# Gated cross-attention with adapters: scores computed transposed, in groups of four heads, with fp32 operands in place of high and low parts

**Profile.** The page is one execution under the profiler, slowest core; times in us unless marked ns, Lnnn a source line. Parts: engine busy times, 40 slices in busy tenths (PEclk is TensorE's granted clock), DMA queues, the critical chain, the costliest instruction groups (busy, mean ns, idle before and its releaser), DMA issues.

```text
span 101.3 us, 1512 instructions; the slowest of 8 cores (95.8 to 101.3 us)
## 1 busy us (share of the span) xinstructions
PE 79.6 (79%) x428; PEld 57.9 (57%) x428; DVE 73.7 (73%) x229; ACT 58.2 (57%) x189; POOL 76.4 (75%) x72
## 2 busy tenths in 40 slices
PE   4930794999993896999968526978595999999990
PEld 3710683989860654868435305645363476886780
DVE  5244942968684899979999990999498969565531
ACT  1303665157999467968578882787485676243200
POOL 7023492778409999998999999999999999969200
PEclk9997558999999999999999999999999999999999
DMA  1449996599999982079973800000000000000162
GB/s 41 126 129 346 209 295 229 193 299 330 343 349 330 342 354 82 11 236 343 343 320 55 362 10 0 0 0 0 0 3 0 6 0 0 0 0 29 74 227 83
DMA packets 5352, 15.45 MB, mean 153 GB/s; under 512 B 1752, under 2 KB 2136, under 8 KB 4064
## 3 DMA queue, kind: packets, MB, share of 16 engines
q0 software_dynamic: 1184, 8.41, 24.2%
q1 hardware_dynamic: 3728, 6.89, 21.0%
q10 hardware_dynamic: 432, 0.07, 0.4%
HBM read 14.31 MB, written 1.05 MB: 152 GB/s over the span
## 4 chain that ended last, share of the span: by engine, by line
POOL 42%; DMA 22%; PE 12%; SPq 8%; DVE 7%; issue 5%; ACT 1%; DVEq 0%; POOLq 0%
POOL probs L271 15%; DMA w_spare<-in_L_ffn_W,w_index 14%; DMA ids_rows<-in_L_ffn_ids 8%; POOL x_sb L277 6%; POOL wp_l L265 5%; POOL wp_h L263 4%; PE bank L629 4%; PE bank L631 3%; PE bank L630 3%; DVE w_mixed L527 3%; POOL w_l L194 2%; DVE scores L506 2%; POOL rstd L250 2%; POOL wq_raw L243 2%; POOL xn L324 2%
## 5 line engine op out<-in xcount | busy, mean ns | idle before, releaser
L388 ACT ACTIVATE probs<-scores,neg_max 128x129 f32<-128x129 f32 x64 | 25.0, 394 | 4.6 <-DVE neg_max L506 4.6
L271 POOL TENSOR_TENSOR probs<-probs,z_inv 128x512 f32<-128x512 f32 x16 | 21.5, 1346 | 0.5 <-DVE z_inv L514 0.4
L687 PE MATMUL bank<-ident,probs 128*128 128x128 f32 x64 | 10.1, 280 | 10.2 <-POOL probs L271 10.1
L527 DVE SCALAR_TENSOR_TENSOR w_mixed<-w_spare,mix,w_mixed 128x1024 f32<-128x1024 f32 x8 | 16.6, 2080 | 1.6 <-DMA w_spare<-in_L_ffn_W,w_index 1.6
L506 DVE CUSTOM_DVE_ANT_0 scores<-bank,mask_bf 128x128 f32<-128x128 f32 x64 | 14.5, 282 | 3.0 <-PE bank L680 3.0
L687 PEld LDWEIGHTS bank<-ident,probs 128*128 128x128 f32 x64 | 7.3, 141 | 15.4 <-POOL probs L271 14.5
L397 ACT COPY probs_t<-bank 128x512 f32<-128x512 f32 x16 | 9.2, 576 | 7.2 <-PE bank L687 7.2
L388 ACT ACTIVATION_READ_ACCUMULATOR probs<-scores,neg_max 128x1 f32 x64 | 12.0, 188 | 0.0
L250 POOL TENSOR_TENSOR rstd<-var_eps,minus_half 128x1 f32<-128x1 f32 x8 | 5.6, 705 | 8.0 <-DVE var_eps L474 8.0
L636 PE MATMUL bank<-ident,xn 128*128 128x128 f32 x32 | 6.5, 352 | 4.9 <-ACT xn L363 4.3
L470 DVE BATCH_NORM_STATS2 bn<-x_sb 128x6 f32<-128x512 f32 x8 | 5.6, 694 | 5.0 <-DMA x_sb<-in_x 4.7
(11 more groups left out here) (81 smaller groups left out, 205.2 us busy)
## 6 DMA issues: line engine op xcount, KB each, us to landing
x_sb<-in_x SPq DMA_DIRECT2D x4, 256.0 KB, 7.6
wq_raw<-in_wq SPq DMA_DIRECT2D x4, 256.0 KB, 9.6
wv_raw<-in_wv SPq DMA_DIRECT2D x1, 1024.0 KB, 12.7
wp_raw<-in_wproj SPq DMA_DIRECT2D x1, 1024.0 KB, 9.7
wk_raw<-in_wk SPq DMA_DIRECT2D x1, 768.0 KB, 9.3
out<-x_sb SPq DMA_DIRECT2D x3, 256.0 KB, 2.1
ctx_t<-in_context SPq DMA_DIRECT2D x1, 256.0 KB, 9.3
wk_raw<-in_wk SPq DMA_DIRECT2D x1, 256.0 KB, 8.3
```

What stands on the lines that cost most here:

```text
L271: nc.gpsimd.tensor_tensor(probs[j % 4][:, :, 0:M], probs[j % 4][:, :, 0:M], z_inv[:, j % 4, :].unsqueeze(2).to_broadcast([P, HG, M]), ALU. ...
L388: last = nc.scalar.activation(probs[j % 4][:, h, :], scores[j % 2][:, h, :], ACT.Exp, bias=neg_max[:, j % 4, h:h + 1], scale=-1.0, accum_o ...
L527: nc.vector.scalar_tensor_tensor(out=w_mixed[:, part], in0=adapter[k][:, part], scalar=mix[:, k:k + 1], in1=w_mixed[:, part], op0=ALU.mult ...
L687: last = nc.tensor.transpose(bank[PT_BANK[j % 2]][:, h * P:h * P + P], probs[j % 4][:, h, 0:M], ident[:])
```

**Starting point.**

| | before |
|---|---|
| time, median of 3 | 102.88 us (102.16, 102.88 and 105.03) |
| span of the profiled execution, slowest core | 101.3 us (cores: 95.8 to 101.3) |
| busy: TensorE, VectorE, ScalarE, GpSimd | 79.6, 73.7, 58.2, 76.4 us |
| chain that ended last | GpSimd 42%, DMA 22%, TensorE 12%, VectorE 7% |
| DMA | 15.45 MB, mostly in the first 55 us |

**Computes.**

```python
# x (2, 2048, 512), ctx (2, 128, 512), mask (2, 2048, 128), 16 heads of 32, all fp32
def softmax1(attn):                     # one more column with score 0, dropped after the softmax
    padded = jnp.pad(attn, ((0, 0), (0, 0), (0, 0), (0, 1)))
    return jax.nn.softmax(padded, axis=-1)[..., :-1]

q = heads(layernorm(x) @ Wq); k, v = heads(ctx @ Wk), heads(ctx @ Wv)
attn = softmax1(jnp.where(mask, neg, q @ k.T * 32 ** -0.5))
x = x + tanh(g_xattn) * ((attn @ v) @ Wproj + bproj)

Wsel, bsel = W[ids], b[ids]             # 8 of 32 adapters, each 512 x 512
ffn = einsum('k,kod,bsd->bso', weights, Wsel, layernorm(x)) + einsum('k,ko->o', weights, bsel)
x = x + tanh(g_ffn) * ffn
```

**Change tried.** One [128 x 512] bank now holds a head's scores with the 128 context positions on the partitions and all 512 rows of x on the columns, so attention is four groups and four banks, and the product with v reads the exponentials as they are. The mask comes in as a matmul with a diagonal of -1e38. Each head's scores use 32 partitions of k and q (a row tile of 32 rows by 128 columns). VectorE's transposing reduction takes, in each 32x32 block, the maximum over the 32 context positions for each row of x; a transpose and a second reduction join the four blocks, VectorE spreads the result, and a matmul of ones with the negated values subtracts them in PSUM. Column sums are a matmul with ones, the extra column of the softmax a matmul of its own, and the division acts on the product with v. There are no high and low parts: q, k, projection and FFN are fp32 matmuls. All eight adapters have buffers of their own and are asked for in one go, once wv is in; VectorE mixes half of the columns of each, ScalarE scales and GpSimd adds the other half. Small inputs come in one packed array. Tiles of the FFN go transpose, move, products, one after the other. Lines that are only removed are not repeated here.

```diff
+            def add_adapter(k):
+                pool.wait_ge(scaled, k + 1)
+                if k > 1:
+                    pool.wait_ge(mixed_p, k - 1)
+                nc.gpsimd.tensor_tensor(w_mixed[:, PART_P], adapter[k][:, PART_P], w_mixed[:, PART_P],
+                                        ALU.add).then_inc(mixed_p, 1)
+            def spread_pad(g):
+                pool.wait_ge(pad_ready, g + 1)
+                if g >= 2:
+                    pool.wait_ge(z_mm, g - 1)
+                nc.gpsimd.tensor_tensor(pad_rows[g % 2][:], pad[g % 2][:].unsqueeze(1).to_broadcast([P, TB, B32]),
+                                        pick.unsqueeze(2).to_broadcast([P, TB, B32]), ALU.mult).then_inc(pad_rows_ready, 1)
...
+            pool.wait_ge(wv_in, 16)
+            for k in range(NK):
                 load_adapter(k)
+            nc.gpsimd.indirect_dma_start(
+                out=b_rows[:], out_offset=None, in_=ffn_b,
+                in_offset=bass.IndirectOffsetOnAxis(ap=ids_rows[:, 0:1], axis=0)).then_inc(b_in, 16)
+            spread_pad(0)
+            spread_pad(1)
+            add_adapter(1)
+            add_adapter(2)
+            pool.wait_ge(bias_in, 16)
+            pool.wait_ge(tanh_ready, 1)
+            nc.gpsimd.tensor_scalar(bias_p[:], bias_p[:], tanh_g[:, 0:1], 0.0, ALU.mult, ALU.add).then_inc(bias_p_ready, 1)
+            spread_pad(2)
+            add_adapter(3)
+            add_adapter(4)
+            spread_pad(3)
+            add_adapter(5)
+            add_adapter(6)
+            pool.wait_ge(bias_p_ready, 1)
+            pool.wait_ge(xn_a, 2)
+            pool.wait_ge(xn_v, 2)
+            for t in range(T):
+                add_projection_bias(t)
+            add_adapter(7)
...
+            def exponentials(g):
+                act.wait_ge(top_kept, g + 1)
+                if g >= 2:
+                    act.wait_ge(pad_rows_ready, g - 1)
+                nc.scalar.activation(pad[g % 2][:], top[g % 2][:], ACT.Exp, scale=-SCALE).then_inc(pad_ready, 1)
+                act.wait_ge(shifted, g + 1)
+                if g >= 2:
+                    act.wait_ge(z_mm, g - 1)
                 for h in range(HG):
+                    nc.scalar.activation(probs[g % 2][:, h, :], S[h][:], ACT.Exp, scale=SCALE).then_inc(exp_ready, 1)
+            def scale_adapter(k):
+                act.wait_ge(w_in[k], 16)
+                if k == 0:
+                    act.wait_ge(mix_ready, 1)
+                nc.scalar.activation(adapter[k][:, PART_P], adapter[k][:, PART_P], ACT.Copy,
+                                     scale=mix[:, k:k + 1]).then_inc(scaled, 1)
...
+            for g in range(GROUPS):
+                exponentials(g)
+                if g + 1 < GROUPS:
+                    move_q(g + 1)
+                if g == GROUPS - 2:
+                    act.wait_ge(bias_mm, 1)
+                    nc.scalar.copy(bias_f[:], TR[:]).then_inc(bias_f_ready, 1)
+                for k in SCALED_AFTER[g]:
+                    scale_adapter(k)
+            def move_ht(t):
                 act.wait_ge(ht_mm, t + 1)
+                nc.scalar.copy(xt[:, :, tile(t)], four(HT[t])).then_inc(ht_ready, 1)
...
+            def maxima(g):
+                i = g % 2
+                dve.wait_ge(s_mm, g + 1)
+                if g == 0:
+                    dve.wait_ge(consts_ready, 3)
+                if g >= 2:
+                    dve.wait_ge(tr_mm, g - 1)
+                for h in range(HG):
+                    last = nc.vector.tensor_reduce(block_max[i][:, h, 0:TB], S[h][:].rearrange("p (b t) -> p b t", t=B32),
+                                                   AXIS.X, ALU.max, apply_transpose=True)
+                last.then_inc(max_ready, 1)
+            def shifts(g):
+                i = g % 2
+                dve.wait_ge(tr_mm, g + 1)
+                if g >= 2:
+                    dve.wait_ge(pad_ready, g - 1)
+                nc.vector.tensor_reduce(TR[:, P:P + B32], TR[:, 0:P].rearrange("p (k t) -> p t k", k=P // B32),
+                                        AXIS.X, ALU.max).then_inc(top_ready, 1)
+                dve.wait_ge(top_ready, g + 1)
+                if g >= 2:
+                    dve.wait_ge(shifted, g - 1)
+                nc.vector.scalar_tensor_tensor(out=shift_rows[i][:],
+                                               in0=TR[:, P:P + B32].unsqueeze(1).to_broadcast([P, TB, B32]), scalar=0.0,
+                                               in1=minus_pick[:].unsqueeze(2).to_broadcast([P, TB, B32]),
+                                               op0=ALU.max, op1=ALU.mult).then_inc(shift_rows_ready, 1)
+                nc.vector.tensor_scalar(top[i][:], TR[:, P:P + B32], 0.0, None, ALU.max).then_inc(top_kept, 1)
+            def divide(g):
+                dve.wait_ge(z_mm, g + 1)
+                nc.vector.tensor_reduce(z_pick[:], Z[:].rearrange("p (b t) -> p b t", t=B32), AXIS.X, ALU.max,
+                                        apply_transpose=True).then_inc(z_picked, 1)
+                dve.wait_ge(z_picked, g + 1)
+                nc.vector.reciprocal(z_inv[:], z_pick[:]).then_inc(z_inverted, 1)
+                dve.wait_ge(z_inverted, g + 1)
+                nc.vector.transpose(z_wide[:].rearrange("p b t -> p (b t)"),
+                                    z_inv[:].unsqueeze(2).to_broadcast([P, TB, B32])).then_inc(z_spread, 1)
+                dve.wait_ge(z_spread, g + 1)
+                dve.wait_ge(o_mm, g + 1)
+                nc.vector.tensor_tensor(o_sb[:, g, :], O[:], z_wide[:].rearrange("p b t -> p (b t)"),
+                                        ALU.mult).then_inc(o_ready, 1)
+            def mix_adapter(k):
+                dve.wait_ge(w_in[k], 16)
+                for n, part in enumerate(MIX_V):
+                    if k == 0:
+                        if n == 0:
+                            dve.wait_ge(mix_ready, 1)
+                        nc.vector.tensor_scalar(w_mixed[:, part], w_mixed[:, part], mix[:, 0:1], None,
+                                                ALU.mult).then_inc(mixed_v, 1)
+                    else:
+                        dve.wait_ge(mixed_v, 2 * (k - 1) + n + 1)
+                        nc.vector.scalar_tensor_tensor(out=w_mixed[:, part], in0=adapter[k][:, part],
+                                                       scalar=mix[:, k:k + 1], in1=w_mixed[:, part],
+                                                       op0=ALU.mult, op1=ALU.add).then_inc(mixed_v, 1)
...
+            maxima(0)
+            dve.wait_ge(k_mm, 2)
+            nc.vector.tensor_copy(k_sb[:, 1:GROUPS, :].rearrange("p g m -> p (g m)"),
+                                  Z[:, 0:(GROUPS - 1) * M]).then_inc(k_ready, 1)
+            shifts(0)
+            mix_adapter(0)
+            for g in range(1, GROUPS):
+                maxima(g)
+                shifts(g)
+                divide(g - 1)
+                for k in range(3 * g - 2, min(3 * g + 1, NK)):
+                    mix_adapter(k)
+            divide(GROUPS - 1)
...
+            def group_queries(g, blocks):
+                if blocks[0] == 0:
+                    pe.wait_ge(wq_in[g], 16)
+                    pe.wait_ge(q_ready, g + 1)
+                last = queries(g, QB[:], slice(0, TOK), blocks)
+                if KB - 1 in blocks:
+                    last.then_inc(q_mm, 1)
+            def scores(g):
+                if g == 0:
+                    pe.wait_ge(eye_ready, 1)
+                    pe.wait_ge(mask_ready, 1)
+                for h in range(HG):
+                    if g:
+                        pe.wait_ge(exp_ready, HG * (g - 1) + h + 1)
+                    mm(S[h][:], eye_masked[:], mask_bf[:], start=True, stop=False)
+                pe.wait_ge(k_ready, 1 if g == 0 else 2)
+                pe.wait_ge(q_ready, g + 2)
+                for h in range(HG):
+                    last = mm(S[h][:], k_sb[head(h), g, :], q_sb[head(h), g, :], start=False, stop=True)
+                last.then_inc(s_mm, 1)
+            def transpose_maxima(g):
+                pe.wait_ge(max_ready, g + 1)
+                if g == 0:
+                    pe.wait_ge(q_ready, 2)
+                else:
+                    pe.wait_ge(top_kept, g)
+                if g == GROUPS - 1:
+                    pe.wait_ge(bias_f_ready, 1)
+                nc.tensor.transpose(TR[:, 0:P], block_max[g % 2][:].rearrange("p h b -> p (h b)"), ident).then_inc(tr_mm, 1)
+            def subtract_maxima(g):
+                pe.wait_ge(shift_rows_ready, g + 1)
+                for h in range(HG):
+                    last = mm(S[h][:], ones[head(h), :], shift_rows[g % 2][head(h)].rearrange("p b t -> p (b t)"),
+                              start=False, stop=True, skip_group_check=True)
+                last.then_inc(shifted, 1)
+            def products(g):
+                pe.wait_ge(exp_ready, HG * (g + 1))
+                if g == 0:
+                    pe.wait_ge(v_ready, 1)
+                else:
+                    pe.wait_ge(o_ready, g)
```

(113 more changed lines are left out.)

658 lines of the change are left out of this document (147 added, 511 removed).

**Forecast.** A serial chain of four attention groups, some 10 us each, was to bring the first normalised FFN tile at about 75 us; 75 + 20 + 0.4 + about 2.7 gives span 98, and 1.6 more gives 99.5 us, range 93 to 109.

**After the run.** Change in run time: +5.7%.

| | before | after |
|---|---|---|
| time, median | 102.52 us (101.6 to 105.03, 4 runs) | 109.1 us (107.79 to 112.81, 4 runs) |
| ratio | | 1.0573, 95% interval 1.0404 to 1.0742 |
| profiled execution: time, span of the slowest core | not listed, 101.3 us | 107.79 us, 106.0 us (cores: 102.1 to 106.0) |
| busy TensorE, VectorE, ScalarE, GpSimd | 79.6, 73.7, 58.2, 76.4 us | 94.2, 53.9, 31.4, 48.8 us |

The change makes the kernel slower by 5.7%. VectorE, ScalarE and GpSimd lose 27, 46 and 36% of their busy time, and TensorE gains 15 us.

What follows compares the result with a forecast made beforehand.

Steps and rivals of the forecast that it cites:

- The end: FFN from the first normalised tile: 20 us to the last product, 0.4, then about 2.7 for the store.
- the wait for transpose and move: In each of four FFN tiles, products wait for their own transpose and move, 1.3 us each, formerly under other products.
- the length of attention: Scores start near 19 us, four groups follow, and the last group is divided at 65 to 68 us.
- Start: Beginning of attention: scores were to start near 19 us.
- First group: Some 10 us: maxima 2.7, transpose and spreading 1.6, subtraction 1.0, exponentials 2.4, next scores 1.9, handing over about 0.5.
- Second and third group: Middle of attention: some 10 us of serial chain each, plus about 2 us each for mixing three adapters.
- Three adapters to mix add about 2 us each: Mixing three adapters in each of the second and third attention groups lengthens each group by about 2 us.
- Last group: Fourth attention group: some 10 us of serial chain, divided at 65 to 68 us.
- the maxima: First step of each attention group's chain, put at 2.7 us.
- the four row tiles of scores: Scores in attention: four fp32 matmuls on separate tiles run together and count as one.
- the reductions over 32x32 blocks: VectorE reductions in each attention group, sized like plain passes over 512 columns, 0.6 to 0.7 us.
- neither way in which the prediction saw the time end slower, near 109: Row tiles done one after another, or 32x32 reductions taking twice a plain pass: 2.5 us or more per group.

**Why the prediction was wrong.**

The prediction was 99.5 us with a range of 93 to 109, and faster as the likeliest case; 109.1 was measured, 5.7% slower.

**Main cause.** The kernel is slower because its end, projection and FFN behind attention, takes TensorE 28.35 us instead of 17.5, and attention ends only 6.2 us earlier. 3.5 us of both figures are five projection products that the kernel before does inside attention; without them the end loses 7.35 us and attention wins 2.7. Of the 7.35, 5.7 are the price of 26 fp32 products in place of three passes each (0.91 against 0.70 us) and 2.7 the FFN's waits for its own moves, less 1 us of gaps before. TensorE is the limit there before (busy 17.37 of 17.50 us) and after (its only gaps are the four waits). With a quarter of the contraction left out of projection and FFN, which brings their fp32 products to the TensorE time of three passes, the ratio to the kernel before fell from 1.057 to 1.021. With VectorE's mixing of adapters 1 to 7 left out as well it fell to 1.003. The kernel before does that mixing too: this second part is what it costs between the steps of the new chain, and is part of why attention won so little.

**The end was forecast rightly from its first FFN tile on.** The step was 20 us from the first normalised tile to the last product, then 0.4 and 2.7 for addition and store. Measured were 19.3 us from the first transposes to the last product, 0.4 for the addition and 2.1 more to the end of the span. An fp32 product was put at 0.9 us and took 0.91, the wait for transpose and move at 1.3 us a tile and took 1.1.

**The step that failed is the length of attention.** It said that scores start near 19 us, that each of four groups takes about 10 us, two of them 2 more for mixing, and that so the last group is divided at 65 to 68 us and the first FFN tile normalised at about 75. On the slowest core these came at 77.8 and 83.3. 77.8 lies 11.3 us behind the middle of the forecast's 65 to 68. Its terms, and what they measured:

- Start: 20.3 us and not 19, so 1.3. It was sized from the inputs alone. The warm-up is now of fp32 products, 12 of them in 12.9 us, and holds the first transposes until 14.2 us, though the first rows are normalised at 8.6. With six warm-up products the first group came 2 to 4 us earlier and the time fell by about 2 us. On several cores the rest was lost to the adapters and bias rows, for which TensorE or VectorE then waited.
- First group: 15.7 us and not 10, the largest miss, 5.7. The sum left out TensorE's own work in it: the product with wv (3.6 us) and all four products of the next queries (3.6) stand in line between its scores and the next. On the other seven cores it took 13.1 to 14.1. On the slowest core VectorE also stood still for 4.85 us before it copied k, which left TensorE idle for 2.55 of the 5.7 us; the last section tells of it.
- Second and third group: 24.8 us together and not 24. The sum is right here and its steps are not, which is luck. "Three adapters to mix add about 2 us each" was to hold for both; the second took 9.6 us without any of it, and the third 15.2. VectorE came to its maxima 2.9 us late, mostly since one mixing step of 0.74 us stood behind a GpSimd addition and took 2.86; TensorE was idle for 2.5 us and then had 0.63 of its clock for 3 us. When the mixing was left out and the bias rows were asked for first, that group took 10.9 us on every core. When the mixing was only moved to later groups, the kernel took 114.96 us, as six steps beside GpSimd's additions took 10.5 us instead of 4.05.
- Last group: 17.0 us to the end of its division, where the sum leaves 12 to 15 (65 to 68, less 19 + 10 + 24). Projection products of the earlier groups stand in TensorE's order before its products with v, which so began at 72.3 us, 1.4 after the last exponential.

From the division to the first normalised FFN tile the sum had 7 to 10 us, for GpSimd's bias rows and last adapter; it took 5.5. GpSimd came to that tile's layer norm 0.7 us late, and it didn't matter, since TensorE was at its projection products until 84.15.

Inside a group the terms were right: the maxima took 2.5 us for 2.7, the four row tiles of scores 1.07, about as one product, and the reductions over 32x32 blocks 0.68 each, like a plain pass. So neither way in which the prediction saw the time end slower, near 109, was the one that happened, and that 109.1 came out is a coincidence.

**Chances.** 0.24 was given to slower by over 2%. The prediction compared a new chain with an old one by its length and gave the end 3 us for dearer products and 5 for waits; it counted no dearer products in projection, and it did not set the whole TensorE work of the end, 28.35 against 17.5 us, against what attention had to win.

**What to carry to other kernels.**

When a change takes work off the engine in the chain and puts more on the one that is busiest anyway, add up the second engine's work by stages: here attention won 6.2 us and the end lost 10.85 (2.7 and 7.35, with five products of projection that moved from one to the other left aside). fp32 products in place of three split passes cost 0.91 us against 0.70 for 512 columns, and here 26 of them stood where TensorE had next to no gaps, so that the whole difference of 5.7 us showed. In a sum over a chain, put in what the busiest engine does between two steps of it, too: the first group was 3 to 4 us longer than its chain of steps on the cores where no engine stood still, and 5.7 on the slowest. Work put as filler between steps of a chain on an engine with a fixed order must be sized with what it meets (here a GpSimd addition, behind which a step of 0.74 us took 2.86, and data that had yet to land), and moving it may make it longer (six steps in 10.5 us instead of 4.05).

**What the runs showed that was not expected.**

- A VectorE step with two SBUF inputs, one of the adapters' mixing: 0.74 us alone, 2.86 when it began 0.26 us after a GpSimd addition of 2.57 us.
- A stop of VectorE that no row explains. In each traced kernel with twelve warm-up products one to four cores stood still before the copy of k, though TensorE's product was there. Core 0 of the changed kernel:

```profile
22.45 2.51 DVE L357 TRANSPOSE_TENSOR_REDUCE block_max<-bank 128x16 f32<-128x512 f32 x4 [5.68 <-PE bank L502]
29.81 0.56 DVE L430 COPY k_sb<-bank 128x384 f32<-128x384 f32 x1 [4.85 <-remote]
```

The copy's product ended at 25.3 us. Other cores did the same copy after 0.3 to 1.3 us. In the kernel with a quarter of the contraction left out, core 7 stopped for 5.96 us and ended last, at 103.3 us; the four cores that didn't stop ended at 96.8 to 99.7. So the stop sets the slowest core in some executions. In the profiled execution of the changed kernel its share is small: core 3, which didn't stop, ended at 105.1 us against 106.0. With six warm-up products the copy of k came earlier and no core stopped there, but ScalarE stood still for 5.0 us before its exponentials on cores 5 and 7, up to 30.3 and 30.6 us. All these stops ended between 26 and 32 us, while the adapters' gather fills the DMA, but core 5 of the changed kernel moved 411 GB/s from 20 to 25 us without a stop, and core 0, which stopped, 424. The cause stays open; no run tried it.
- After some of TensorE's waits of 2.5 us and more between 46 and 58 us its granted clock had a mean of 0.50 to 0.63 for 3 to 4 us, that is mostly or wholly the lower of its two levels, 1.2 and 2.4 GHz, and the same products took up to 1.8 times as long (2.02 us for 1.12). A wait can so cost more than its own length. But in the changed kernel all eight cores had the same wait of 2.5 us before the third group's transpose, and only two of them (0 and 2) a lower clock behind it. And the clock fell without a wait too: core 4 was granted 0.81 from 27 to 31 us, with TensorE busy without a gap from 25 us on.
